# Attention scores as three 65-row matmuls instead of two stacked ones, with the bias as a matmul

## The chip, the cores and the metric

The kernel runs on one core of a Trainium2 chip. The metric is the device time of one execution in microseconds (us), the lower the better. A measurement of this kernel tells about 0.2% (8 us).

## What is computed

Eight layers in one launch on 1250 rows of 512 features: four graph layers and four feed-forward layers, each added to x behind a layer norm. Two of the feed-forward layers, L0_ffn and L3_ffn, are transformer blocks: layer norm, attention with 8 heads of 64 features over all 1250 rows, output projection, router and experts. L3_ffn's query and key projections have a bias, L0_ffn's have none. The part that matters, in short:

```python
for h in range(8):                                  # each of the two attentions
    q, k = x @ wq[h] + bq[h], x @ wk[h] + bk[h]     # 1250 x 64 (bq, bk in L3_ffn alone)
    p = softmax(q @ k.T / 8, axis=-1)               # 1250 x 1250
    ctx[:, 64 * h:64 * h + 64] = p @ v[h]
```

## The kernel before, in words

`attention` runs twice, from `transformer`. The 1250 rows are T = 10 tiles of P = 125, and a row of 1250 columns is three chunks `CH` of 500, 500 and 250, one PSUM bank each. All query and key values are split into a high part in the reduced type f32r and a low part, the rest, so that products of f32r matmuls come close to fp32.

For head h, `project` on TensorE makes Q and K of the head together as a 128-partition result (Q above, K below): 12 matmuls a chunk, three (`three`) for each of the four 128-row slices of x. `take_projections` brings them to SBUF. ScalarE writes, per chunk, the high parts Q1[0:64], K1[0:64] and K2[0:64]; VectorE, after the third of these, writes K1[64:128] (low part of K), Q2[0:64] (low part of Q) and Q1[64:128] (Q again). So Q1 is Q's high part twice, K1 is K's high part over its low part, Q2 is Q's low part with the row of negated maxima as row 64, and K2 is K's high part with a row of ones.

`score` (line 787) makes plain scores of the next head, in PSUM banks 6 and 7, from which VectorE's `maxima` (line 955) takes each row's maximum. `minus_max` turns the ten columns of negated maxima into a row by small matmuls (line 813), and ScalarE's `take_row` copies it to Q2[64]. `score_t` (lines 795 and 796) makes the transposed scores less the maximum, in banks 3 to 5, with two matmuls per chunk: K1 by Q1 over 128 rows, K2 by Q2 over 65 rows. ScalarE takes the exponential (line 893) into PT, and `times_v` (line 804) multiplies by V with a block of ones beside it, in fp32, accumulating over the ten tiles in banks 0 to 2. Each such product shows as two passes.

The order is written by hand in `schedule` and is the same on the three engines. Tile t of head h is: three `score_t` of head h, mixed with three `score` of head h + 1, and `times_v` of tile t - 1. Behind the tenth tile stands `between`: the last `times_v`, `minus_max(h + 1)`, and `project(h + 2)`, which writes banks 3 to 5. The first tile of the next head waits until ScalarE and VectorE have taken this projection (`qk_hi`, `qk_lo`) and the row (`row_hi`). VectorE's `finish` of the head before (a reciprocal of 64 x 250 and a multiply, lines 969 and 971) lies in tiles 0 to 4; `split_hi` and `split_lo`, the split of the next weights, lie at tile 5. Head 0 has a longer entry: projection of head 0, all its maxima mixed with the projection of head 1, then the row. Heads 6 and 7 project nothing further, and head 7 makes no scores of a next head.

Where there is a bias, SyncE loads it as a column (`bcol`, 128 values, one in each partition), ScalarE adds it in its copies (Identity with bias, line 871), and VectorE in `rest` (line 924) and in the copy of Q (line 937). Without one these are lines 872, 925 and 940.

Of the kernel before, what the change touches and what calls it, by code (L numbers as in the profile page):

```python
# [6 lines left out]
N = 1250  # L7
# [674 lines left out]
def attention(nc, k, x1, w_qk, b_qk, Vall, ctxT, room):  # L682
# [11 lines left out]
    with ExitStack() as ctx:  # L694
# [11 lines left out]
        bias = b_qk is not None  # L706
        bcol = sb("b_cols", [128, 2])
        LOADS = 32 if bias else 16
        Q1, Q2 = sb("Q_hi_twice", [128, 2, N], f32r), sb("Q_lo_max", [DH + 1, 2, N], f32r)
        K1, K2 = sb("K_hi_lo", [128, 2, N], f32r), sb("K_hi_one", [DH + 1, 2, N], f32r)  # L710
# [10 lines left out]
        negm_ready, inv_ready, norm_out = (sem(n) for n in ("negm_ready", "inv_ready", "norm_out"))  # L721
# [4 lines left out]
        ROW = [ps[DH:DH + 1, SQ, 0:500], ps[DH:DH + 1, SQ + 1, 0:500], ps[0:1, SQ, 0:250]]  # L726

# [24 lines left out]
        with nc.Block() as block:  # L752
            @block.sync
            def _(sp):
                def load_weights(h, wait):
                    sp.wait_ge(w_split, wait)
                    sp.dma_start(wraw[:, :, :], w_qk[bass.ds(h, 1)].rearrange("o p c n -> p (o c) n"))\
                        .then_inc(w_in, 16)
                    if bias:
                        sp.dma_start(bcol[:, bass.ds(h % 2, 1)], b_qk[bass.ds(h, 1)].rearrange("o p n -> p (o n)")).then_inc(w_in, 16)  # L760
# [5 lines left out]
            def _(pe):  # L766
                pe.sem_inc(pv_done, 1)
                pe.wait_ge(ones_set, 2)

                def project(h, between=lambda: None):  # L770

                    pe.wait_ge(w_split, h + 2)
                    for n, (c0, cn) in enumerate(CH):
                        o = ps[:, ST + n, 0:cn]
                        for c in range(C):
                            mm = three(pe, o, (wph[:, c, :], wpl[:, c, :]), [x[:, c, c0:c0 + cn] for x in x1],
                                       c == 0, c == C - 1)
# [12 lines left out]
                def score_t(h, j, t, n):  # L790
# [3 lines left out]
                    o = ps[0:P, ST + n, 0:cn]  # L794
# [51 lines left out]
                pe.wait_ge(qk_hi, 9)  # L846
                pe.wait_ge(qk_lo, 9)
# [12 lines left out]
            def _(act):  # L860
# [54 lines left out]
            def _(v):  # L915
# [1200 lines left out]
```

## Time and profile before

| | us |
|---|---|
| median of three runs | 3899.15 |
| lowest and highest | 3894.93 and 3900.6 |
| the profiled execution, its time and its span | 3900.6 and 3898.9 |
| PE (TensorE matmul) busy | 2943.6 (75%) |
| PEld (weight loads) busy | 1988.3 (51%) |
| DVE (VectorE) busy | 1631.0 (42%) |
| ACT (ScalarE) busy | 808.3 (21%) |
| first attention, from and to | 930 and 1378 |
| attention with bias, from and to | 3144 and 3597 |

Shares of busy time are means over stages with different limits; what the two attentions wait for is read from their own stretches. The duration that the timeline gives a matmul contains its latency, and the next one starts before it ends; so the time that a matmul takes of TensorE is read from the distance between two starts. PEclk is the granted clock of TensorE as a share of 2.4 GHz: 1.00 is 2.4 and 0.50 is 1.2 GHz.

### The profile page before, as it was taken

What the parts mean: (1) busy time and instruction counts of PE and PEld (TensorE: products, weight loads), DVE (VectorE), ACT (ScalarE), POOL (GpSimd) and SP (SyncE); (2) the same over time, 40 slices, a digit from 0 to 9 for tenths busy, and PEclk for the clock granted to TensorE, in tenths of its full rate; (3) what the DMA queues carried; (4) which work ended last, traced back from release to release, by engine and by line L of the source; (5) the groups of instructions that cost most, each with busy time, mean ns of one, the idle gap of its engine ahead of it and who ended that gap; (6) DMA issues with size and microseconds to landing.
All of it is one profiled execution on the core that took longest, in us unless ns stands there. A gap on an engine that the chain in (4) does not pass through costs nothing. (4 is left out here: it accounts for less than half of the span.)

```text
span 3898.9 us, 41895 instructions
## 1 busy us (share of the span) xinstructions
PE 2943.6 (75%) x12919; PEld 1988.3 (51%) x12920; DVE 1631.0 (42%) x3241; ACT 808.3 (21%) x1669; POOL 187.3 (5%) x215
## 2 busy tenths in 40 slices
PE   5888739976999972998578589965865688898735
PEld 3555516555666641665264266653643556665523
DVE  6777651134566532343523601030132346565323
ACT  1222310103444410111201211110111124443100
POOL 0000000000000003111100000001010000000033
PEclk9999869998999975998788799967977899999767
DMA  6000270200000005996420300005322000000054
GB/s 244 2 0 0 49 220 13 51 22 9 6 6 3 0 3 151 307 312 198 115 108 2 80 6 11 1 1 166 122 70 51 25 11 4 5 3 0 1 171 131
DMA packets 123973, 261.27 MB, mean 67 GB/s; under 512 B 40586, under 2 KB 41818, under 8 KB 122587
## 3 DMA queue, kind: packets, MB, share of 16 engines
q1 hardware_dynamic: 47643, 122.34, 10.3%
q10 hardware_dynamic: 46848, 92.38, 7.3%
q0 software_dynamic: 29376, 45.16, 4.0%
q8 instruction: 63, 1.03, 0.1%
q14 instruction: 43, 0.35, 0.0%
HBM read 185.71 MB, written 74.02 MB: 67 GB/s over the span
## 5 line engine op out<-in xcount | busy, mean ns | idle before, releaser
L804 PE MATMUL ps<-probs,V 125*128 125x500 f32 (+1 forms) x960 | 376.9, 514 | 0.0
L955 DVE TENSOR_REDUCE mx<-ps 125x1 f32<-125x500 f32 (+1 forms) x480 | 269.8, 588 | 170.0 <-PE ps L787 167.4
L893 ACT ACTIVATE probs<-ps 125x500 f32<-125x500 f32 (+1 forms) x480 | 230.9, 517 | 373.8 <-PE ps L796 363.4
L243 PE MATMUL ps<-onehot_src,onehot_dst 125*128 x1200 | 259.5, 356 | 42.3 <-DVE onehot_dst L219 16.1
L218 DVE TENSOR_SCALAR onehot_src<-iota,src_f 125x1250 f16 x400 | 218.2, 545 | 113.4 <-PE ps L243 100.7
L795 PE MATMUL ps<-Q_hi_twice,K_hi_lo 128*125 128x500 f32 (+1 forms) x480 | 208.7, 435 | 61.2 <-DVE Q_hi_twice L937 32.2
L787 PE MATMUL ps<-K_hi_lo,Q_hi_twice 128*125 128x500 f32 (+1 forms) x480 | 219.5, 464 | 16.0 <-DVE mx L955 7.3
L1377 PE MATMUL ps<-w2s,hT 128*78 128x512 f32 (+1 forms) x480 | 218.1, 601 | 3.6 <-ACT hT L1402 3.6
L804 PEld LDWEIGHTS ps<-probs,V 125*128 125x128 f32 x960 | 164.0, 192 | 105.9 <-issue 105.0
L1442 DVE COPY yb<-ps 78x512 f32<-78x512 f32 (+1 forms) x100 | 68.8, 688 | 348.4 <-PE ps L1377 270.3
L243 PEld LDWEIGHTS ps<-onehot_src,onehot_dst 125*128 x1200 | 121.7, 102 | 173.7 <-issue 118.7
L633 PE MATMUL ps<-w,xT 128*125 128x512 f32 x400 | 177.2, 606 | 32.7 <-PEq L1663 28.7
L1357 PE MATMUL ps<-ident,xb 78*128 78x78 f32 (+1 forms) x400 | 50.1, 265 | 193.9 <-DMA xb<-buf 166.4
L796 PE MATMUL ps<-Q_lo_max,K_hi_one 65*125 65x500 f32 (+1 forms) x480 | 182.4, 382 | 0.0
L1402 ACT ACTIVATE hT<-ps,b1s 128x78 f32<-128x78 f32 (+1 forms) x240 | 66.6, 342 | 465.2 <-PE ps L1368 436.6
L412 PE MATMUL ps<-ident,xn 125*128 125x125 f32 x280 | 46.5, 348 | 153.8 <-DVE xn L386 153.8
L1368 PE MATMUL ps<-xbT,room 128*128 128x78 f32 (+1 forms) x1280 | 160.1, 287 | 0.5 <-issue 0.5
L969 DVE RECIPROCAL room<-room 64x250 f32<-64x250 f32 x80 | 136.8, 1710 | 54.8 <-ACT room L902 52.4
L1357 PEld LDWEIGHTS ps<-ident,xb 78*128 78x128 f32 (+1 forms) x400 | 37.8, 148 | 236.6 <-DMA xb<-buf 149.7
L1368 PEld LDWEIGHTS ps<-xbT,room 128*128 128x128 f32 x1280 | 156.5, 204 | 2.2 <-issue 2.2
L787 PEld LDWEIGHTS ps<-K_hi_lo,Q_hi_twice 128*125 128x125 f32 x480 | 99.8, 208 | 90.9 <-DVE mx L955 51.4
L633 PEld LDWEIGHTS ps<-w,xT 128*125 128x125 f32 x400 | 76.4, 192 | 130.5 <-issue 130.5
(341 smaller groups left out, 4681.8 us busy)
## 6 DMA issues: line engine op xcount, KB each, us to landing
room<-in_L_ffn_w_p ACTq DMA_DIRECT2D x72, 512.0 KB, 5.6
w2s<-in_L_ffn_w ACTq DMA_DIRECT2D x72, 512.0 KB, 6.6
buf<-zeros SPq DMA_DIRECT2D x37, 512.0 KB
slabs<-ah_spill SPq DMA_DIRECT2D x20, 585.9 KB
xb<-buf SPq DMA_DIRECT2D x64, 156.0 KB
yb<-yb POOLq DMA_DIRECT2D x64, 156.0 KB, 6.6
xb<-buf SPq DMA_DIRECT2D x36, 250.0 KB
tv<-in_L_ffn_tv_W_p SPq DMA_DIRECT2D x2, 4096.0 KB
```

Source lines behind the costliest of these rows:

```text
L218: v.tensor_scalar(ohs[:, slot, :].rearrange("p o n -> p (o n)"), io16[:, 0:N], sF[:, bass.ds(tile, 1)], None, ALU.is_equal)
L243: mm_ = pe.matmul(ps[:, 3 * half + c, 0:cn], ohd[:, slot, :].rearrange("p o n -> p (o n)"), ohs[:, slot, c0:c0 + cn].rearrange("p o n -> p ...
L633: mm = pe.matmul(k.ps[0:P, i % 8, :], lhsT[:, c, P * i:P * i + P], w[:, c, :], start=(c == 0), stop=(c == C - 1))
L787: pe.matmul(ps[0:P, SQ + cc % 2, 0:cn], Q1[:, j, P * t:P * t + P], K1[:, j, c0:c0 + cn], start=True, stop=True).then_inc(s_done, 1)
L795: pe.matmul(o, K1[:, j, P * t:P * t + P], Q1[:, j, c0:c0 + cn], start=True, stop=False)
L796: pe.matmul(o, K2[:, j, P * t:P * t + P], Q2[:, j, c0:c0 + cn], start=False, stop=True)\
L804: mm = pe.matmul(ps[:, ACC + n, 0:cn], V[:, t, :], PT[:, t % 2, c0:c0 + cn], start=(t == 0), stop=(t == T - 1))
L893: act.activation(PT[:, t % 2, c0:c0 + cn], ps[0:P, ST + n, 0:cn], ACT.Exp, scale=SCALE).then_inc(p_out, 1)
L955: v.tensor_reduce(mx[:, t, n:n + 1], ps[0:P, SQ + cc % 2, 0:cn], AX.X, ALU.max)\
L969: v.reciprocal(inv[:, m % 2, :], cu[DH:128, c0:c0 + PIECE]).then_inc(inv_ready, 1)
L1368: mm = pe.matmul(ps[:, 4 * s + 1, R * m:R * m + R], w1s[:, w, c, 128 * m:128 * m + 128], xbT[:, s, parity, c, :], start=(c == 0), stop=(c ...
L1377: mm = pe.matmul(ps[0:R, 4 * s + 2, :], hT[:, s, m, :], w2s[:, w, m, :], start=(m == 0), stop=(m == FC - 1))
```

## The change

The stacked tiles Q1, Q2, K1 and K2 are replaced by two pairs of 65-row tiles: QT and KT, high and low, each with its 64 features and one row more. Row 64 of KT is ones (high) and zeros (low); row 64 of QT is the row of negated maxima, now split like the rest, so VectorE gets a `take_row` of its own with a semaphore `row_lo`. `score_t` calls `three`: high by high, high by low, low by high, each over 65 rows. `score` takes the high parts alone, over 64 rows (before, K's low part was in it). `take_projections` is two copies on ScalarE and two subtractions on VectorE per chunk. The bias is loaded as one row, split into bh and bl, and added in `project` by two one-row matmuls per chunk against a row of ones; the copies and subtractions carry no bias. Two more memsets stand at the start of VectorE's queue.

```diff
-        bcol = sb("b_cols", [128, 2])
-        Q1, Q2 = sb("Q_hi_twice", [128, 2, N], f32r), sb("Q_lo_max", [DH + 1, 2, N], f32r)
-        K1, K2 = sb("K_hi_lo", [128, 2, N], f32r), sb("K_hi_one", [DH + 1, 2, N], f32r)
+        braw = sb("b_raw", [1, 128])
+        bh, bl = pair("b", [1, 128])
+        one = sb("one_r", [1, 500], f32r)
+        QT, KT = pair("QT", [DH + 1, 2, N]), pair("KT", [DH + 1, 2, N])
...
-                        sp.dma_start(bcol[:, bass.ds(h % 2, 1)], b_qk[bass.ds(h, 1)].rearrange("o p n -> p (o n)")).then_inc(w_in, 16)
+                        sp.dma_start(braw[:, :], b_qk[bass.ds(h, 1), :]).then_inc(w_in, 16)
...
@@ TensorE: project
+                        if bias:
+                            pe.matmul(o, bh[:, :], one[0:1, 0:cn], start=False, stop=False)
+                            pe.matmul(o, bl[:, :], one[0:1, 0:cn], start=False, stop=True).then_inc(proj_done, 1)
@@ TensorE: score
-                    pe.matmul(ps[0:P, SQ + cc % 2, 0:cn], Q1[:, j, P * t:P * t + P], K1[:, j, c0:c0 + cn],
-                              start=True, stop=True).then_inc(s_done, 1)
+                    pe.matmul(ps[0:P, SQ + cc % 2, 0:cn], QT[0][0:DH, j, P * t:P * t + P],
+                              KT[0][0:DH, j, c0:c0 + cn], start=True, stop=True).then_inc(s_done, 1)
@@ TensorE: score_t
-                    pe.matmul(o, K1[:, j, P * t:P * t + P], Q1[:, j, c0:c0 + cn], start=True, stop=False)
-                    pe.matmul(o, K2[:, j, P * t:P * t + P], Q2[:, j, c0:c0 + cn], start=False, stop=True)\
-                        .then_inc(st_done, 1)
+                    three(pe, ps[0:P, ST + n, 0:cn], [x[:, j, P * t:P * t + P] for x in KT],
+                          [x[:, j, c0:c0 + cn] for x in QT], True, True).then_inc(st_done, 1)
@@ TensorE: tiles, t == 0
-                            ready = h * 9 + 18 if has_next else H * 9
+                            ready = h * 6 + 12 if has_next else H * 6
                             pe.wait_ge(qk_hi, ready)
                             pe.wait_ge(qk_lo, ready)
                             pe.wait_ge(row_hi, h * 3 + 3)
+                            pe.wait_ge(row_lo, h * 3 + 3)
@@ ScalarE: split_hi, take_projections
+                        act.activation(bh[:, :], braw[:, :], ACT.Copy).then_inc(w_hi, 1)
...
-                        rounded(Q1[0:DH, j, c0:c0 + cn], ps[0:DH, ST + n, 0:cn], bq).then_inc(qk_hi, 1)
-                        rounded(K1[0:DH, j, c0:c0 + cn], ps[DH:128, ST + n, 0:cn], bk).then_inc(qk_hi, 1)
-                        rounded(K2[0:DH, j, c0:c0 + cn], ps[DH:128, ST + n, 0:cn], bk).then_inc(qk_hi, 1)
+                        act.activation(QT[0][0:DH, j, c0:c0 + cn], ps[0:DH, ST + n, 0:cn], ACT.Copy)\
+                            .then_inc(qk_hi, 1)
+                        act.activation(KT[0][0:DH, j, c0:c0 + cn], ps[DH:128, ST + n, 0:cn], ACT.Copy)\
+                            .then_inc(qk_hi, 1)
@@ VectorE: set-up, take_projections, split_lo, take_row
-                v.memset(K2[DH:DH + 1, :, :].bitcast(fp32), 1.0).then_inc(ones_set, 1)
+                v.memset(KT[0][DH:DH + 1, :, :].bitcast(fp32), 1.0).then_inc(ones_set, 1)
+                v.memset(KT[1][DH:DH + 1, :, :].bitcast(fp32), 0.0).then_inc(ones_set, 1)
                 v.memset(V[:, :, DH:128], 1.0).then_inc(ones_set, 1)
+                v.memset(one[:, :].bitcast(fp32), 1.0).then_inc(ones_set, 1)
+
+                def take_projections(h, j):
+                    for n, (c0, cn) in enumerate(CH):
+                        v.wait_ge(qk_hi, h * 6 + (2 * n + 2))
+                        v.tensor_tensor(QT[1][0:DH, j, c0:c0 + cn], ps[0:DH, ST + n, 0:cn],
+                                        QT[0][0:DH, j, c0:c0 + cn].bitcast(fp32), ALU.subtract).then_inc(qk_lo, 1)
+                        v.tensor_tensor(KT[1][0:DH, j, c0:c0 + cn], ps[DH:128, ST + n, 0:cn],
+                                        KT[0][0:DH, j, c0:c0 + cn].bitcast(fp32), ALU.subtract).then_inc(qk_lo, 1)
...
-                        rest(K1[DH:128, j, c0:c0 + cn], ps[DH:128, ST + n, 0:cn],
-                             K1[0:DH, j, c0:c0 + cn].bitcast(fp32), bk).then_inc(qk_lo, 1)
-                        rest(Q2[0:DH, j, c0:c0 + cn], ps[0:DH, ST + n, 0:cn],
-                             Q1[0:DH, j, c0:c0 + cn].bitcast(fp32), bq).then_inc(qk_lo, 1)
-                        if bias:
-                            v.tensor_scalar(Q1[DH:128, j, c0:c0 + cn], ps[0:DH, ST + n, 0:cn], bq, None, ALU.add)\
-                                .then_inc(qk_lo, 1)
-                        else:
-                            v.tensor_copy(Q1[DH:128, j, c0:c0 + cn], ps[0:DH, ST + n, 0:cn]).then_inc(qk_lo, 1)
...
+                        v.tensor_tensor(bl[:, :], braw[:, :], bh[:, :].bitcast(fp32), ALU.subtract)
...
+                def take_row(h, j):
+                    for n, (c0, cn) in enumerate(CH):
+                        v.wait_ge(row_hi, h * 3 + (n + 1))
+                        v.tensor_tensor(QT[1][DH:DH + 1, j, c0:c0 + cn], ROW[n],
+                                        QT[0][DH:DH + 1, j, c0:c0 + cn].bitcast(fp32), ALU.subtract)\
+                            .then_inc(row_lo, 1)
@@ VectorE: between, and once before schedule
                         take_v(h + 1)
+                        take_row(h + 1, 1 - j)
...
                 take_projections(1, 1)
+                take_row(0, 0)
```

## Rows read from the trace of the kernel before

**Rows 1.** The page's costliest groups: busy us, mean ns; idle before, releaser.

```profile
L955 DVE TENSOR_REDUCE mx<-ps 125x1 f32<-125x500 f32 (+1 forms) x480 | 269.8, 588 | 170.0 <-PE ps L787 167.4
...
L969 DVE RECIPROCAL room<-room 64x250 f32<-64x250 f32 x80 | 136.8, 1710 | 54.8 <-ACT room L902 52.4
...
L796 PE MATMUL ps<-Q_lo_max,K_hi_one 65*125 65x500 f32 (+1 forms) x480 | 182.4, 382 | 0.0
```

**Rows 2.** Timeline of TensorE, tile 5 of a head: start us, duration us.

```profile
3373.72 0.57 PE L795 MATMUL ps<-Q_hi_twice,K_hi_lo 128*125 128x500 f32 x1
3374.13 0.39 PE L796 MATMUL ps<-Q_lo_max,K_hi_one 65*125 65x500 f32 x1
...
3375.27 0.28 PE L795 MATMUL ps<-Q_hi_twice,K_hi_lo 128*125 128x250 f32 x1
...
3375.50 1.00 PE L804 MATMUL ps<-probs,V 125*128 125x500 f32 x2
...
3377.54 0.57 PE L795 MATMUL ps<-Q_hi_twice,K_hi_lo 128*125 128x500 f32 x1
```

**Rows 3.** Tile 4: from:to, length, busy us of PE, PEld, DVE, ACT, POOL.

```profile
3369.89:3373.72 3.83, 3.83 (x18) 2.58 (x16) 3.66 (x6) 1.45 (x3) 0.00 (x0) 1.00 0.00 0
```

**Rows 4.** Timeline across the stall after a projection, without and with bias.

```profile
1022.23 0.58 ACT L872 ACTIVATE Q_hi_twice<-ps 64x500 fp32r<-64x500 f32 x1 [1.05 <-PE ps L732]
...
1023.32 0.57 ACT L872 ACTIVATE K_hi_one<-ps 64x500 fp32r<-64x500 f32 x1
...
1026.94 0.41 DVE L940 CAST Q_hi_twice<-ps 64x250 fp32r<-64x250 f32 x1
...
1027.67 0.78 PE L795 MATMUL ps<-Q_hi_twice,K_hi_lo 128*125 128x500 f32 x1 [4.09 <-DVE Q_hi_twice L940]
...
3349.03 0.73 DVE L937 TENSOR_SCALAR Q_hi_twice<-ps,b_cols 64x500 fp32r<-64x500 f32 x1
```

**Rows 5.** TensorE's waits, first and biased attention: total us, times, longest.

```profile
PE ps L795 <- DVE Q_hi_twice L940: 26.4, 7, 4.1
...
PE ps L787 <- DVE Q_hi_twice L940: 3.9, 1, 3.9
...
PE ps L795 <- DVE Q_hi_twice L937: 32.2, 7, 4.7
...
PE ps L795 <- ACT Q_lo_max L886: 1.2, 1, 1.2
```

**Rows 6.** Busy us in stretches; the granted clock is third from the end.

```profile
1090.04:1105.83 15.79, 15.79 (x62) 10.13 (x61) 14.88 (x21) 6.30 (x13) 0.00 (x0) 1.00 0.00 1
1026.60:1030.00 3.40, 2.33 (x6) 1.90 (x7) 1.40 (x3) 0.59 (x1) 0.00 (x0) 0.50 0.00 0
1030.00:1033.40 3.40, 3.40 (x11) 2.85 (x10) 2.76 (x3) 1.68 (x4) 0.00 (x0) 0.50 0.00 0
1027.67:1035.86 8.19, 8.19 (x25) 5.98 (x25) 5.75 (x9) 3.11 (x6) 0.00 (x0) 0.65 0.00 0
3518.89:3527.20 8.31, 8.31 (x25) 6.18 (x25) 5.85 (x9) 3.11 (x6) 0.00 (x0) 0.63 0.00 0
1035.86:1062.72 26.86, 26.86 (x108) 18.23 (x106) 20.09 (x30) 10.63 (x22) 0.00 (x0) 1.00 0.03 10
```

**Rows 7.** Two shorter stalls in the experts' stage, and the clock behind each.

```profile
2751.20 1.07 PE L1357 MATMUL ps<-ident,xb 125*128 125x125 f32 x8 [1.95 <-issue]
...
2769.34 1.07 PE L1357 MATMUL ps<-ident,xb 125*128 125x125 f32 x8 [2.44 <-issue]
...
2751.20:2755.00 3.80, 3.45 (x29) 3.22 (x30) 1.26 (x2) 0.00 (x0) 0.00 (x0) 1.00 0.94 349
2770.80:2774.10 3.30, 3.30 (x15) 3.30 (x16) 0.48 (x1) 0.00 (x0) 0.00 (x0) 0.50 0.91 305
```

**Rows 8.** VectorE's start of the two attention stages.

```profile
930.78 2.14 DVE L919 MEMSET K_hi_one<- 1x2500 f32 x1 [32.30 <-PEq L477]
...
3148.81 0.69 DVE L944 TENSOR_TENSOR w_lo<-room,w_hi 128x512 fp32r<-128x512 f32 x1 [0.78 <-ACT w_hi L867]
```

More of the change, by code:

```diff
@@ L720, in attention @@
         s_out, p_out, qk_lo, ctx_out = (sem(n) for n in ("s_out", "p_out", "qk_lo", "ctx_out"))
-        negm_ready, inv_ready, norm_out = (sem(n) for n in ("negm_ready", "inv_ready", "norm_out"))
+        row_lo, negm_ready, inv_ready, norm_out = (sem(n) for n in ("row_lo", "negm_ready", "inv_ready",
+                                                                    "norm_out"))
         max_steps = sem("max_steps")
@@ L726, in attention @@
         ROW = [ps[DH:DH + 1, SQ, 0:500], ps[DH:DH + 1, SQ + 1, 0:500], ps[0:1, SQ, 0:250]]
+        bias = b_qk is not None
+        LOADS = 32 if bias else 16
         def three(pe, out, l, r, start, stop):
@@ L767, in _ @@
                 pe.sem_inc(pv_done, 1)
-                pe.wait_ge(ones_set, 2)
+                pe.wait_ge(ones_set, 4)
                 def project(h, between=lambda: None):
@@ L776, in project @@
                             mm = three(pe, o, (wph[:, c, :], wpl[:, c, :]), [x[:, c, c0:c0 + cn] for x in x1],
-                                       c == 0, c == C - 1)
-                            if c == C - 1:
+                                       c == 0, c == C - 1 and not bias)
+                            if c == C - 1 and not bias:
                                 mm.then_inc(proj_done, 1)
                             between()
+                        if bias:
+                            pe.matmul(o, bh[:, :], one[0:1, 0:cn], start=False, stop=False)
+                            pe.matmul(o, bl[:, :], one[0:1, 0:cn], start=False, stop=True).then_inc(proj_done, 1)
                 def score(h, j, cc):
@@ L845, in _ @@
                 project(0)
-                pe.wait_ge(qk_hi, 9)
-                pe.wait_ge(qk_lo, 9)
+                pe.wait_ge(qk_hi, 6)
+                pe.wait_ge(qk_lo, 6)
                 todo = iter(range(3 * T))
@@ L885, in take_row @@
                         act.wait_ge(row_done, h * 3 + (n + 1))
-                        act.activation(Q2[DH:DH + 1, j, c0:c0 + cn], ROW[n], ACT.Copy).then_inc(row_hi, 1)
+                        act.activation(QT[0][DH:DH + 1, j, c0:c0 + cn], ROW[n], ACT.Copy).then_inc(row_hi, 1)
                 def tiles(h, j, those, has_next, has_second):
@@ L917, in _ @@
                 v.sem_inc(norm_out, 1)
-                v.memset(K2[DH:DH + 1, :, :].bitcast(fp32), 1.0).then_inc(ones_set, 1)
+                v.memset(KT[0][DH:DH + 1, :, :].bitcast(fp32), 1.0).then_inc(ones_set, 1)
+                v.memset(KT[1][DH:DH + 1, :, :].bitcast(fp32), 0.0).then_inc(ones_set, 1)
                 v.memset(V[:, :, DH:128], 1.0).then_inc(ones_set, 1)
-                def rest(out, psum, hi, b):
-                    if bias:
-                        return v.scalar_tensor_tensor(out, psum, b, hi, ALU.add, ALU.subtract)
-                    return v.tensor_tensor(out, psum, hi, ALU.subtract)
@@ L927, in take_projections @@
-                def take_projections(h, j):
-                    bq, bk = bcol[0:DH, j:j + 1], bcol[DH:128, j:j + 1]
-                    for n, (c0, cn) in enumerate(CH):
-                        v.wait_ge(qk_hi, h * 9 + (3 * n + 3))
-                        rest(K1[DH:128, j, c0:c0 + cn], ps[DH:128, ST + n, 0:cn],
-                             K1[0:DH, j, c0:c0 + cn].bitcast(fp32), bk).then_inc(qk_lo, 1)
-                        rest(Q2[0:DH, j, c0:c0 + cn], ps[0:DH, ST + n, 0:cn],
-                             Q1[0:DH, j, c0:c0 + cn].bitcast(fp32), bq).then_inc(qk_lo, 1)
-                        if bias:
-                            v.tensor_scalar(Q1[DH:128, j, c0:c0 + cn], ps[0:DH, ST + n, 0:cn], bq, None, ALU.add)\
-                                .then_inc(qk_lo, 1)
-                        else:
-                            v.tensor_copy(Q1[DH:128, j, c0:c0 + cn], ps[0:DH, ST + n, 0:cn]).then_inc(qk_lo, 1)
@@ L942, in split_lo @@
-                def split_lo(h):
-                    v.wait_ge(w_hi, h + 1)
+                v.memset(one[:, :].bitcast(fp32), 1.0).then_inc(ones_set, 1)
[6 more added lines that the diff above has]
+                                        KT[0][0:DH, j, c0:c0 + cn].bitcast(fp32), ALU.subtract).then_inc(qk_lo, 1)
@@ L944, in split_lo @@
+                def split_lo(h):
+                    parts = 2 if bias else 1
+                    v.wait_ge(w_hi, h * parts + parts)
+                    if bias:
+                        v.tensor_tensor(bl[:, :], braw[:, :], bh[:, :].bitcast(fp32), ALU.subtract)
                     v.tensor_tensor(wpl[:, :, :], wraw[:, :, :], wph[:, :, :].bitcast(fp32), ALU.subtract)\
```

9 lines of the change are left out of this document (1 added, 8 removed).

## The prediction, made before the change was run

> **What bounds the kernel now.** I read the costliest groups first [rows 1], then TensorE's timeline inside one head of the attention [rows 2], the busy time of a tile and of the starts of heads [rows 3, 6], the stall between two heads [rows 4], the list of waits [rows 5], and the granted clock around stalls [rows 6, 7]. Only the two attention stages change: about 930 to 1378 us (first transformer, no bias) and 3144 to 3597 us (last transformer, with bias), 8 heads of 10 row tiles each.
>
> In a tile TensorE does not rest: 500-wide pieces of a score matmul start (3375.27 - 3374.13) / 5 = 0.228 us apart, 250-wide ones (3375.50 - 3375.27) / 2 = 0.115 us, and the tile repeats after 3377.54 - 3373.72 = 3.82 us [rows 2]. Six pieces of 500 and three of 250 are 6 x 0.228 + 3 x 0.115 = 1.71 us; the other 2.11 us are the six fp32 passes of probabilities by V. The sum is the period, and the window of the tile before it (tile 4) shows PE busy 3.83 of 3.83 us [rows 3]. There VectorE is busy 3.66 us, because the reciprocal of the head before lies in tiles 0 to 4 [rows 1, 3]: it is nearly a second bound there, and not in tiles 5 to 9.
>
> Between heads TensorE stands still. After its last projection matmul it waits for ScalarE's three copies and VectorE's three operations per chunk, 4.09 us in the first attention [rows 4]; the waits give seven such stops of up to 4.1 us there and seven of up to 4.7 us in the biased one, and one of 3.9 us after the first projection [rows 5]. The clock then falls: 0.50, the 1.2 GHz level, from 1026.6 to 1033.4 us, 1.00 or 2.4 GHz again in the tiles behind [rows 6]. Tiles 0 and 1 of a head together take 8.19 and 8.31 us in the first and last of twelve such starts [rows 6] (mean of the twelve 8.27), tiles 2 to 8 26.86 us, 3.84 each.
>
> **The change part by part.** (1) A transposed score piece is three matmuls of at most 65 rows in place of two (128 and 65 rows). Added: 16 heads x 10 tiles x (500 + 500 + 250 columns). The five starts counted above take in 65-row and 128-row matmuls (lines 796, 795, 787) at one pitch [rows 2], so rows of contraction do not price them. 160 x (2 x 0.228 + 0.115) = 160 x 0.571 = **+91.4 us**. PE has nothing idle in a tile, so all of it is on the path; the lone score for the maxima drops from 128 to 64 rows and costs the same. The rule for this in the Trainium skill, TensorE: Matmul & The Clock Gate, section Back-to-back issue gap, is columns / 2.4 GHz plus 2.5 ns: an estimate by it is 211 and 107 ns a piece and 84.6 us for this term, which would make the sum 3957; the rows show 0.228 and 0.115 us in place.
>
> (2) The stall between heads. Now, after chunk 2 is projected: ScalarE 1022.23 to 1023.89, VectorE from then to 1027.35 in six operations, TensorE at 1027.67 [rows 4]. After: two copies (ends about 1023.42), two subtractions of 0.71 us pitch to 24.87, two of about 0.43 to 25.74, TensorE at about 1026.05. Saved 1.6 us. With bias VectorE's 500-wide operation is 0.73 us [rows 4], the wait 4.7 us; plain copies and subtractions give the same 2.5 us, less 0.23 because two bias matmuls of chunk 3 cover it: 2.4 us saved. Seven times each (six between heads, one after the first projection; behind that the maxima of head 0 keep VectorE the bound, so it is passed on in full): 7 x 1.6 + 7 x 2.4 = **-28.0 us**. The seventh wait of each list, before head 0's first tile, is VectorE's nine operations behind the maxima; it loses three and gains the three row subtractions: 0 and -0.5 us.
>
> (3) Bias by matmul: six one-row matmuls per head, 4 x 0.228 + 2 x 0.115 = 1.14 us if a one-row matmul streams as line 796 does (nearest row). Seven of eight projections lie on the path, one partly at the low clock; head 1's is among the VectorE-bound maxima: **+8.5 us**. Bounds: 4 (partly hidden) and 16 (all at 1.2 GHz).
>
> (4) The starts of heads. Work of tiles 0 (three score_t matmuls and one of score a piece, no V product) and 1 becomes, at 2.4 GHz, 4 x 0.571 + (3.82 + 0.571) = 6.67 us. With no clock drop VectorE holds tile 1: third maximum at about 3.0, reciprocal 1.71 [rows 1], multiply 0.41 like the 64 x 250 operation of [rows 4], maximum 0.7, to 5.9, then 1.35 of V products: 7.25. With the low clock for 3.4 us, half as long as in [rows 6]: about 8.6. As long as now: 9.5. The shorter stall is 2.2 to 2.5 us. Stalls near that size, in the experts' stage: after 2.44 us the clock is 0.50, after 1.95 us it stays 1.00 [rows 7]. Mine lie nearer the first. So I take a drop in most heads, shorter than now: 8.5 us, against 8.27 + 2 x 0.571 = 9.41 already charged: 12 x 0.91 = **-11 us** (0 to -26).
>
> (5) VectorE-bound tiles: in every second head tiles 2 to 5 take 15.79 us, 3.95 each instead of 3.83 [rows 6]; at 4.39 us TensorE alone decides. Six such heads give up 6 x 4 x 0.1 = **-2.5 us**.
>
> (6) Set-up: another memset of 2500 columns (2.14 us [rows 8]) and one of 500 (about 0.43 by the same rate) stand ahead of take_v and split_lo in VectorE's queue, and the first projection waits for split_lo. 2.6 us in the first attention; in the biased one VectorE idled 0.78 us ahead of split_lo [rows 8], so some 2.0 us (1.8 to 2.6): **+4.6 us**.
>
> (7) Rest: head 7's first tile now waits for VectorE's last row subtraction behind ScalarE's last row copy (stall 1.2 us [rows 5] plus about 0.45, twice), added matmuls at the low clock in head 0, -0.5 from (2): **+1.2 us**. At nothing: split of the 128-element bias (ScalarE and VectorE idle beside tile 5), VectorE's three row subtractions between heads, 0.4 to 0.7 us each, which end before the 5 us of chunk 1 projection do (without that cover 1.8 us a head, 22 us in all), and the bias load, one row for 128 four-byte ones, waited for by no tile.
>
> Sum: 91.4 - 28.0 + 8.5 - 11 - 2.5 + 4.6 + 1.2 = +64. The profiled execution took 3900.6 us (span 3898.9), the highest of three with median 3899.15; I forecast **3964 us**, 3955 to 3971 if the pattern is right.
>
> **The rivals.** *The clock holds.* The shorter stalls drop it no more: 12 x (8.5 - 7.25) = 15 us less, 3949. For it: the 1.95 us gap. Against: 2.44 us drops it. *The clock stays down as long as now:* 12 x (9.5 - 8.5) more, 3976. For it: a gap of 2.44 us drops it like one of 4 us. Against: it works again 1.6 us sooner. *VectorE hides the new matmuls* in tiles 1 to 4 of six heads per layer: 48 x 0.571 = 27 us less, 3937. For: 3.66 of 3.83 us busy; against: PE's pieces alone fill the period. *Each matmul streams at the page's gap:* 3957. *The row subtractions are late:* 22 us more, 3986. *Faster than before:* a matmul of 64 or 65 rows at less than a 128-row one. All four matmuls of a piece are now short, 4 x 91.4 = 366 us in all; the time turns below 3900 once they run 17% cheaper, 0.189 us for 500 columns, and at half price, with tiles 1 to 4 held at VectorE's 3.83 us, it would be near 3815. Against it: line 796's pitch. That splitting adds no matmul, because the stacked form issued three anyway, is excluded by the rows: one of 795 and one of 796 per piece.
>
> **How the numbers follow.** Chances: forecast pattern 0.50, clock holds 0.16, clock as now 0.18, hidden by VectorE 0.06, shorter gap 0.04, late rows 0.03, cheap short matmuls 0.03. 3944 to 3984 takes in the first, second, third and fifth with the bounds of (3) and (4). A measurement tells some 0.2%, 8 us, from no change. Slower 0.95; within 0.2% 0.02 (several savings at their ends together); faster 0.03.
>
> **What would show it.** Right: tiles 2 to 8 of a head at 4.39 to 4.40 us with PE full; stall 2.5 us (2.2 with bias); tiles 0 and 1 near 8.5 us; first projection 2.6 us later; six one-row matmuls at the 500- and 250-column pitch. Wrong: a period nearer 3.9 in tiles 1 to 4 (VectorE hid it), a 64-row matmul with a shorter pitch, a stall still at 4 us with VectorE's row subtraction as its releaser, or no low clock after the stalls.

## The result, and the profile after

The changed kernel takes 4229.7 us median of four runs (4226.22 to 4233.83), against 3899.06 us for the kernel before (four runs too): a ratio of 1.0851, 95% interval 1.0831 to 1.0871, so 331 us slower. The forecast was 3964 us, 3944 to 3984. The direction was right; the size was off by a factor of five, and the range missed it.

The page of the changed kernel first (span, busy shares and three of the costliest groups: busy us, mean ns, idle before). Its score matmul is line 792 (65 rows of [rows 1] had 382 ns), `three` is lines 732 to 734, V products are line 807.

```profile
span 4223.0 us, 42973 instructions
...
PE 3297.0 (78%) x13447; PEld 2078.6 (49%) x13448; DVE 1645.1 (39%) x3253; ACT 799.3 (19%) x1629; POOL 186.4 (4%) x215
...
L732 PE MATMUL ps<-QT_hi,KT_hi 65*125 65x500 f32 (+1 forms) x480 | 245.4, 511 | 35.5 <-DVE KT_lo L929 27.4
...
L792 PE MATMUL ps<-KT_hi,QT_hi 64*125 64x500 f32 (+1 forms) x480 | 238.9, 509 | 6.6 <-DVE KT_lo L929 4.1
...
L734 PE MATMUL ps<-QT_hi,KT_lo 65*125 65x500 f32 (+1 forms) x480 | 185.6, 387 | 0.0
```

The span grew by 324.1 us and PE's busy time by 353. The second and third matmul of `three`, over 65 rows, nearly keep the mean of [rows 1] (line 734: 387 ns), but the 64-row one and the 65-row one behind it show 509 and 511 ns. The timeline of one tile of the changed kernel, the counterpart of [rows 2], shows where the time goes (start us, duration us):

```profile
1104.46 0.57 PE L732 MATMUL ps<-QT_hi,KT_hi 65*125 65x500 f32 x1
1104.87 0.40 PE L733 MATMUL ps<-QT_lo,KT_hi 65*125 65x500 f32 x1
1105.10 0.39 PE L734 MATMUL ps<-QT_hi,KT_lo 65*125 65x500 f32 x1
1105.42 0.49 PE L792 MATMUL ps<-KT_hi,QT_hi 64*125 64x500 f32 x1
1105.83 0.49 PE L732 MATMUL ps<-QT_hi,KT_hi 65*125 65x500 f32 x1
1106.16 0.39 PE L733 MATMUL ps<-QT_lo,KT_hi 65*125 65x500 f32 x1
...
1110.00 0.58 PE L732 MATMUL ps<-QT_hi,KT_hi 65*125 65x500 f32 x1
```

The tile repeats after 1110.00 - 1104.46 = 5.54 us, where 4.39 was forecast. 733 and 734 start 0.23 us apart, the pitch of [rows 2]. But 734 to 792 takes 0.32 us, 792 to the next 732 0.41, and 732 to 733 still 0.33. These three pitches are 1.06 us where three of 0.228 would be 0.68: one 64-row matmul among 65-row ones costs some 0.38 us more, in its own pitch and those around it. The weight loads (PEld) of the same pieces show what is lost:

```profile
1104.87 0.18 PEld L734 LDWEIGHTS ps<-QT_hi,KT_lo 65*125 65x125 f32 x1
1105.41 0.18 PEld L792 LDWEIGHTS ps<-KT_hi,QT_hi 64*125 64x125 f32 x1 [0.36 <-issue]
1105.83 0.18 PEld L732 LDWEIGHTS ps<-QT_hi,KT_hi 65*125 65x125 f32 x1 [0.23 <-issue]
1105.94 0.19 PEld L733 LDWEIGHTS ps<-QT_lo,KT_hi 65*125 65x125 f32 x1
```

The load of line 734 starts at 1104.87, 0.23 us ahead of its matmul at 1105.10, so it is done when the matmul before it ends. The load of 792 starts at 1105.41 with its matmul (1105.42), and so does that of the 732 behind it (1105.83 and 1105.83). Here the Trainium skill has a rule that I did not weigh: TensorEngine Tiling (Array Packing), section Tiling Modes, Key Properties: "Mode switching requires drain". The page lists tiles of 64 rows as another configuration than the one of 128 rows. That a 64-row matmul for which the kernel asks no tiling is issued in that other mode is my inference; with it the trace agrees: the loads of the 64-row matmul and of the one behind it are the two that are not ahead.

The clock is the second thing. Stretches of the changed kernel (length, busy us of PE, PEld, DVE, ACT, POOL, granted clock third from the end), to set beside [rows 6]:

```profile
930.00:1537.00 607.00, 574.00 (x1892) 323.68 (x1891) 272.75 (x418) 175.29 (x344) 0.00 (x0) 0.88 0.01 4
1062.50:1076.20 13.70, 13.70 (x27) 6.79 (x26) 6.32 (x9) 3.11 (x6) 0.00 (x0) 0.50 0.00 0
1061.94:1076.70 14.76, 14.76 (x30) 7.48 (x31) 6.82 (x9) 3.11 (x6) 0.00 (x0) 0.54 0.00 0
1076.70:1082.24 5.54, 5.54 (x20) 2.89 (x19) 3.27 (x6) 1.55 (x3) 0.00 (x0) 1.00 0.00 0
```

After the stall that ends at 1061.94 us the clock is 1.2 GHz for 13.7 us, where it was 6.8 us before, and tiles 0 and 1 of this head take 14.76 us instead of 8.19 [rows 6]. The other starts are like it: the twelve of heads 1 to 6 take 13.4 to 15.8 us, mean 14.9, against 8.27 before. The mean clock over the first attention is 0.88. Before it was 0.94:

```profile
930.00:1378.10 448.10, 407.22 (x1648) 281.75 (x1648) 264.68 (x416) 176.74 (x367) 0.00 (x0) 0.94 0.02 5
```

At two levels of 0.5 and 1 that is 2 x 0.12 x 607 = 146 us at the low level, against 2 x 0.06 x 448 = 54.

### The profile page after: what moved, and what is told of

Its sections match the earlier page's. It is cut to its first block and busy times, and to the rows that moved or that the text cites. A ratio compares the mean times of both kernels' runs of the same rounds, so it can differ in the third digit from the quotient of the medians.

```text
span 4223.0 us, 42973 instructions
## 1 busy us (share of the span) xinstructions
PE 3297.0 (78%) x13447; PEld 2078.6 (49%) x13448; DVE 1645.1 (39%) x3253; ACT 799.3 (19%) x1629; POOL 186.4 (4%) x215
## 3 DMA queue, kind: packets, MB, share of 16 engines
q8 instruction: 65, 1.06, 0.1%
## 5 line engine op out<-in xcount | busy, mean ns | idle before, releaser
L948 DVE TENSOR_REDUCE mx<-ps 125x1 f32<-125x500 f32 (+1 forms) x480 | 281.8, 591 | 468.9 <-PE ps L792 467.6
L807 PE MATMUL ps<-probs,V 125*128 125x500 f32 (+1 forms) x960 | 424.8, 561 | 0.0
L893 ACT ACTIVATE probs<-ps 125x500 f32<-125x500 f32 (+1 forms) x480 | 246.7, 518 | 644.8 <-PE ps L734 644.1
L732 PE MATMUL ps<-QT_hi,KT_hi 65*125 65x500 f32 (+1 forms) x480 | 245.4, 511 | 35.5 <-DVE KT_lo L929 27.4
L792 PE MATMUL ps<-KT_hi,QT_hi 64*125 64x500 f32 (+1 forms) x480 | 238.9, 509 | 6.6 <-DVE KT_lo L929 4.1
L792 PEld LDWEIGHTS ps<-KT_hi,QT_hi 64*125 64x125 f32 x480 | 97.5, 209 | 240.3 <-DVE mx L948 138.0
L733 PE MATMUL ps<-QT_lo,KT_hi 65*125 65x500 f32 (+1 forms) x480 | 185.8, 387 | 0.0
L734 PE MATMUL ps<-QT_hi,KT_lo 65*125 65x500 f32 (+1 forms) x480 | 185.6, 387 | 0.0
L732 PEld LDWEIGHTS ps<-QT_hi,KT_hi 65*125 65x125 f32 x480 | 97.6, 203 | 122.9 <-issue 103.4
```

What stands on the lines that cost most here:

```text
L732: pe.matmul(out, l[0], r[0], start=start, stop=False)
L733: pe.matmul(out, l[0], r[1], start=False, stop=False)
L734: return pe.matmul(out, l[1], r[0], start=False, stop=stop)
L792: pe.matmul(ps[0:P, SQ + cc % 2, 0:cn], QT[0][0:DH, j, P * t:P * t + P], KT[0][0:DH, j, c0:c0 + cn], start=True, stop=True).then_inc(s_don ...
L807: mm = pe.matmul(ps[:, ACC + n, 0:cn], V[:, t, :], PT[:, t % 2, c0:c0 + cn], start=(t == 0), stop=(t == T - 1))
L893: act.activation(PT[:, t % 2, c0:c0 + cn], ps[0:P, ST + n, 0:cn], ACT.Exp, scale=SCALE).then_inc(p_out, 1)
```

## The experiments

The height of a matmul means here the rows of its contraction, the first number in 64*125. Theory A says that each change of height, between 64 rows or fewer and more than 64, costs TensorE time, since the next weights are not loaded ahead. Its rival B puts the time on the form of the change (three matmuls, new waits and copies), A2 on each 64-row matmul by itself. Code that a cut leaves out is marked by three dots.

**Only the score over 64 rows, in the kernel before.**

```diff
-                    pe.matmul(ps[0:P, SQ + cc % 2, 0:cn], Q1[:, j, P * t:P * t + P], K1[:, j, c0:c0 + cn],
+                    pe.matmul(ps[0:P, SQ + cc % 2, 0:cn], Q1[0:DH, j, P * t:P * t + P], K1[0:DH, j, c0:c0 + cn],
```

> The kernel before with one thing of the change: the lone score for the maxima takes 64 rows (Q high by K high) in place of 128. Theory A (a 64-row matmul between matmuls of 65 to 128 rows costs at each change of height, because the next weights are not loaded ahead): in the trace after the change a tile takes 5.55 us where 4.40 was forecast, 1.15 us or 0.38 us per score; so here tiles go from 3.83 to about 4.98 us, 420 scores outside head 0's entry x 0.38 = +161 us, and the low clock behind each stall grows as after the change, another 60 to 110 us: 4120 to 4170 us. Theory B (the three-matmul form, the new waits or the changed copies slow TensorE, the height of the score does not): 3899 us within 10.

Measured: 4135.4 us, ratio 1.0589 (1.0554 to 1.0625). No instruction was added; one matmul in three became half as tall, and the kernel got 232 us slower than the kernel before, which measured 3903.3 us beside it. In its timeline line 787 is the score, and its two neighbours are 65- and 128-row matmuls:

```profile
1095.80 0.39 PE L796 MATMUL ps<-Q_lo_max,K_hi_one 65*125 65x500 f32 x1
1096.12 0.49 PE L787 MATMUL ps<-K_hi_lo,Q_hi_twice 64*125 64x500 f32 x1
1096.54 0.50 PE L795 MATMUL ps<-Q_hi_twice,K_hi_lo 128*125 128x500 f32 x1
1096.88 0.39 PE L796 MATMUL ps<-Q_lo_max,K_hi_one 65*125 65x500 f32 x1
```

0.32, 0.42 and 0.34 us in and around the 64-row matmul, as after the change. The start of head 1, and a tile at 2.4 GHz:

```profile
1052.19:1065.56 13.37, 13.37 (x25) 6.13 (x25) 6.97 (x9) 3.11 (x6) 0.00 (x0) 0.51 0.00 0
1095.39:1100.37 4.98, 4.98 (x18) 2.43 (x16) 1.78 (x3) 1.55 (x3) 0.00 (x0) 1.00 0.00 0
```

4.98 us a tile against 3.83 [rows 3], which is 1.15 for three scores or 0.38 each, and 13.37 us for tiles 0 and 1. B is out: nothing of the changed form is in this kernel.

**The score over 65 rows, in the changed kernel.** Row 64 of Q's high tile is zeroed for it, so that the score is the same number.

```diff
-                    pe.matmul(ps[0:P, SQ + cc % 2, 0:cn], QT[0][0:DH, j, P * t:P * t + P],
-                              KT[0][0:DH, j, c0:c0 + cn], start=True, stop=True).then_inc(s_done, 1)
+                    pe.matmul(ps[0:P, SQ + cc % 2, 0:cn], QT[0][0:DH + 1, j, P * t:P * t + P],
+                              KT[0][0:DH + 1, j, c0:c0 + cn], start=True, stop=True).then_inc(s_done, 1)
...
+                v.memset(QT[0][DH:DH + 1, :, :].bitcast(fp32), 0.0).then_inc(ones_set, 1)
...
                     if has_second:
+                        v.memset(QT[0][DH:DH + 1, j, :].bitcast(fp32), 0.0).then_inc(zeroed, 1)
                         take_projections(h + 2, j)
...
```

> The changed kernel with the lone score over 65 rows in place of 64; row 64 of Q's high tile is set to zero ahead of each projection (a 1250-column memset on VectorE beside the projection, and one of 2500 columns more at the start), so the score is the same number. Theory A: no change of height is left but the bias's one-row matmuls; tiles at 4.40 us, low clock as short as forecast: 3964 + 2 to 5 us for the memsets = about 3967 us (3945 to 3990). Theory B: no change, about 4230 us.

Measured: 4025.3 us, ratio 1.0307 (1.0280 to 1.0333): one row more in one matmul gives back 204 us. But theory A asked for 3967. Tiles 0 and 1 of head 1, the low clock in them, and a later tile:

```profile
1037.58:1048.62 11.04, 11.04 (x31) 7.83 (x31) 7.06 (x9) 3.11 (x6) 0.00 (x0) 0.57 0.00 0
1039.10:1049.30 10.20, 10.20 (x26) 7.15 (x25) 7.23 (x10) 2.53 (x6) 0.00 (x0) 0.50 0.00 0
1079.75:1084.15 4.40, 4.40 (x20) 3.09 (x19) 2.13 (x5) 1.55 (x3) 0.00 (x0) 1.00 0.02 4
```

The later tile is 4.40 us, which the forecast had. What is left over lies at the start of heads: 1.2 GHz for 10.2 us after a stall of 2.50 us, longer than the 6.8 us that followed the 4.09 us stall before. The twelve starts take 9.7 to 12.3 us, mean 10.9. So a second cause was open, and it is not a change of height.

**The 64-row score twice.**

```diff
+                    pe.matmul(ps[0:P, SQ + cc % 2, 0:cn], QT[0][0:DH, j, P * t:P * t + P],
+                              KT[0][0:DH, j, c0:c0 + cn], start=True, stop=True)
                     pe.matmul(ps[0:P, SQ + cc % 2, 0:cn], QT[0][0:DH, j, P * t:P * t + P],
```

> The changed kernel with each lone 64-row score issued twice in a row, same operands, same result. Theory A (the change of height costs, not the matmul): the second one costs only its stream, 0.228 and 0.115 us, 140 tiles x 0.571 = +80 us, with the low clock +90 to 110: about 4330 us. Theory A2 (each 64-row matmul is slow by itself, 0.61 us a piece): 420 x 0.57 = +240 us and more, about 4480 us or above.

Measured: 4446.8 us, ratio 1.1376 (1.1339 to 1.1414), 217 us above the changed kernel: between the two forecasts, so the total alone decides nothing. The timeline does (792 and 794 are the two scores):

```profile
1138.55 0.39 PE L734 MATMUL ps<-QT_hi,KT_lo 65*125 65x500 f32 x1
1138.87 0.49 PE L792 MATMUL ps<-KT_hi,QT_hi 64*125 64x500 f32 x1
1139.20 0.39 PE L794 MATMUL ps<-KT_hi,QT_hi 64*125 64x500 f32 x1
1139.52 0.49 PE L732 MATMUL ps<-QT_hi,KT_hi 65*125 65x500 f32 x1
```

From 734 to the next 732 it is 0.97 us with two scores, against 1105.83 - 1105.10 = 0.73 us with one: the second costs 0.24 us, about one pitch, as A says and not 0.6 as A2 says. Tiles at 2.4 GHz took 6.1 us, 0.56 more, which makes 140 x 0.56 = 78 us. The rest of the 217 us is the clock: tiles at 1.2 GHz take 11.15 us here and they are many (in the first attention the low level lasted 37.5 us behind a stall). The mean granted clock of the whole program, over four runs each, is 0.82 here and 0.85 in the changed kernel. With the two levels 0.5 and 1, 2 x (1 - clock) x span makes that 1579 and 1285 us at 1.2 GHz, and half of the difference, an estimate of what it costs, is 147 us.

**Two of the three scores side by side.**

```diff
                         for n in range(3):
                             score_t(h, j, t, n)
-                            if has_next and n < 2:
-                                score(h + 1, 1 - j, 3 * t + n)
+                        if has_next:
+                            score(h + 1, 1 - j, 3 * t)
+                            score(h + 1, 1 - j, 3 * t + 1)
```

> The changed kernel with the first two scores of a tile behind one another after the three transposed pieces, in place of one after each of the first two pieces: two changes of height fewer per tile, same matmuls. Theory A: 140 tiles x 0.38 = -54 us, and the clock comes back sooner, -10 to -30: about 4155 us. Theory A2 (by the matmul) and B: no change, 4230 us, or some us more where ScalarE or VectorE now wait.

Measured: 4168.2 us, ratio 1.0671 (1.0642 to 1.0701), 62 us less than the changed kernel, with the same matmuls. Two of the six changes of a tile are gone; a tile (up to its last score; x2 is the pair):

```profile
1103.72 0.57 PE L732 MATMUL ps<-QT_hi,KT_hi 65*125 65x500 f32 x1
...
1105.70 0.71 PE L792 MATMUL ps<-KT_hi,QT_hi 64*125 64x500 f32 x2
1106.35 1.10 PE L807 MATMUL ps<-probs,V 125*128 125x500 f32 x2
1107.38 0.38 PE L792 MATMUL ps<-KT_hi,QT_hi 64*125 64x250 f32 x1
```

The tile repeats after 5.15 us against 5.54. A predicted 0.38 less. For the whole A had about 4155 us, A2 and B no change, so A holds again.

**All score matmuls over 128 rows.** Theory C: short matmuls let the clock come back later. The tiles of the kernel with the 65-row score, against which this cut is shown, get rows 65 to 127, zero for Q and ones in K's high part, so they add nothing.

```diff
-        QT, KT = pair("QT", [DH + 1, 2, N]), pair("KT", [DH + 1, 2, N])
+        QT, KT = pair("QT", [128, 2, N]), pair("KT", [128, 2, N])
...
-                    pe.matmul(ps[0:P, SQ + cc % 2, 0:cn], QT[0][0:DH + 1, j, P * t:P * t + P],
-                              KT[0][0:DH + 1, j, c0:c0 + cn], start=True, stop=True).then_inc(s_done, 1)
+                    pe.matmul(ps[0:P, SQ + cc % 2, 0:cn], QT[0][:, j, P * t:P * t + P],
+                              KT[0][:, j, c0:c0 + cn], start=True, stop=True).then_inc(s_done, 1)
...
+                v.memset(QT[1][DH:128, :, :].bitcast(fp32), 0.0).then_inc(ones_set, 1)
...
```

> The changed kernel with all four matmuls of a piece over 128 rows: the tiles of Q and K get rows 65 to 127 of constants whose products are zero (Q's are zero, K's high ones), the lone score as well. With 65 rows everywhere the tiles took the forecast 4.39 us, but the run took 4025 us, and the low clock behind the stalls lasted 7 to 14 us, although the stall had shrunk to 2.5 us. Theory C (matmuls over 65 rows let the clock come back later than matmuls over 128 rows): low clock back to 3 to 7 us a head, total low time in the two attentions from 189 to about 100 us, half of it saved, plus 2 x 4 us for the memsets: 3975 to 3990 us. Theory D (the clock follows something else, as the order or the stalls): 4025 to 4035 us.

Measured: 3984.1 us, ratio 1.0218 (1.0202 to 1.0234): 41 us less than with 65 rows, in spite of one long memset more in each attention. The start of head 1 and its clock:

```profile
1038.88:1046.99 8.11, 8.11 (x31) 6.20 (x31) 5.89 (x9) 3.09 (x6) 0.00 (x0) 0.79 0.00 0
1040.30:1043.70 3.40, 3.40 (x12) 2.84 (x11) 2.56 (x4) 1.30 (x4) 0.00 (x0) 0.50 0.00 0
1043.80:1047.20 3.40, 3.40 (x16) 2.26 (x15) 3.21 (x6) 1.22 (x3) 0.00 (x0) 1.00 0.00 0
```

1.2 GHz for 3.4 us, then 2.4 GHz, and 8.11 us for tiles 0 and 1. Behind the same stall of 2.50 us the same number of columns in the same order brought the clock back after 3.4 us with 128 rows and after 10.2 with 65. The added rows change no result, as their products are zero.

One stall could be chance, but the others say the same. With 128 rows the twelve starts take 7.3 to 9.0 us, mean 8.0, where 65 rows took 10.9. The clock over the first attention, 65 rows first, then 128:

```profile
930.00:1430.70 500.70, 465.92 (x1888) 329.19 (x1888) 278.30 (x425) 173.98 (x343) 0.00 (x0) 0.91 0.02 5
930.00:1414.40 484.40, 442.67 (x1888) 314.19 (x1888) 279.29 (x426) 173.98 (x343) 0.00 (x0) 0.96 0.02 5
```

Over the whole program, as the mean of four runs each, 2 x (1 - clock) x span gives 1183 us at 1.2 GHz with 65 rows and 1071 with 128; the kernel before has 1078 (seven runs) and the changed one 1285. Half of 1183 - 1071 is 56 us, an estimate near the 41 us measured, in which the memset more is contained.

**The second matmul of the kernel before over 128 rows.**

```diff
-        Q1, Q2 = sb("Q_hi_twice", [128, 2, N], f32r), sb("Q_lo_max", [DH + 1, 2, N], f32r)
-        K1, K2 = sb("K_hi_lo", [128, 2, N], f32r), sb("K_hi_one", [DH + 1, 2, N], f32r)
+        Q1, Q2 = sb("Q_hi_twice", [128, 2, N], f32r), sb("Q_lo_max", [128, 2, N], f32r)
+        K1, K2 = sb("K_hi_lo", [128, 2, N], f32r), sb("K_hi_one", [128, 2, N], f32r)
...
-                v.memset(K2[DH:DH + 1, :, :].bitcast(fp32), 1.0).then_inc(ones_set, 1)
+                v.memset(K2[DH:128, :, :].bitcast(fp32), 1.0).then_inc(ones_set, 1)
+                v.memset(Q2[DH:128, :, :].bitcast(fp32), 0.0).then_inc(ones_set, 1)
```

> The kernel before with its second matmul of a piece over 128 rows in place of 65 (Q's low and K's high tile with rows of zeros and ones that add nothing), nothing else but a memset of 2500 columns more. Theory C: the low clock behind the stalls of the first attention falls from 6.8 to 3.4 us in some heads; VectorE holds part of it, so -5 to -15 us, +4 for the memsets: 3885 to 3900 us. Theory D: +4 us.

Measured: 3895.6 us, ratio 0.9984 (0.9974 to 0.9993). The sign fits C, and D's +4 us lies outside the interval; the size is at the limit of what can be told.

**A third matmul in the kernel before.** The 128-row one is issued twice.

```diff
+                    pe.matmul(o, K1[:, j, P * t:P * t + P], Q1[:, j, c0:c0 + cn], start=True, stop=True)
                     pe.matmul(o, K1[:, j, P * t:P * t + P], Q1[:, j, c0:c0 + cn], start=True, stop=False)
```

> The kernel before with a third matmul per transposed piece and nothing else: the 128-row one is issued twice, the second overwriting the first. It is the term of +91.4 us by itself, without changes of height or short matmuls. If a matmul costs TensorE 0.228 and 0.115 us and nothing hides it: tiles at 4.40 us, +91 us, less what VectorE-bound tiles and starts of heads take up (3 to 8 us): 3983 to 3992 us. If VectorE hid it in tiles 1 to 4: 3960 us.

Measured: 3986.3 us, ratio 1.0219 (1.0199 to 1.0238), +84 us against 3902.2 for the kernel before beside it. The start of head 1 and a later tile:

```profile
1033.57:1042.37 8.80, 8.42 (x31) 6.13 (x31) 5.80 (x9) 3.10 (x6) 0.00 (x0) 0.81 0.00 0
1046.77:1051.17 4.40, 4.40 (x21) 3.09 (x19) 3.71 (x6) 1.55 (x3) 0.00 (x0) 1.00 0.00 0
```

4.40 us a tile: the forecast's largest term by itself is right. The tile shown is tile 3, beside which VectorE's reciprocal lies (VectorE is busy for 3.71 us), and it is as long as the others.

**The bias by matmul, alone.**

```diff
+                        if bias:
+                            pe.matmul(o, bh[:, :], one[0:1, 0:cn], start=False, stop=False)
+                            pe.matmul(o, bl[:, :], one[0:1, 0:cn], start=False, stop=True).then_inc(proj_done, 1)
...
```

> The kernel before with the bias alone changed: loaded as a row, split, added by two one-row matmuls per chunk; copies and subtractions without bias. Forecast terms: +8.5 us for the matmuls, -0.6 us a stall for cheaper copies and subtractions (7 x 0.6 = -4) and -0.23 each for what the last pair covers (-1.6): 3902 us. Theory A (a change of height costs): the pair of one-row matmuls takes 0.73 us of a 500-column chunk in place of 0.46, 0.7 us a head more, and the clock comes back no later: 3907 us.

Measured: 3908.4 us, ratio 1.0018 (1.0007 to 1.0029), 7 to 8 us more: nearer to A's 3907 than to 3902, though 5 us between the two are close to what can be told. The changed kernel's timeline shows the one-row matmuls (784, 785) behind the 128-row ones:

```profile
3431.19 0.38 PE L734 MATMUL ps<-x_hi,w_lo 128*128 128x500 f32 x1
3431.50 0.49 PE L784 MATMUL ps<-one_r,b_hi 1*128 1x500 f32 x1
3431.83 0.39 PE L785 MATMUL ps<-one_r,b_lo 1*128 1x500 f32 x1
3432.15 0.38 PE L732 MATMUL ps<-x_hi,w_hi 128*128 128x250 f32 x1
```

0.31, 0.33 and 0.32 us where 0.228 was assumed: 0.73 us a 500-wide chunk added instead of 0.46. The weight loads show the same pattern as at the 64-row score: those of 784 and of the 732 behind start with their matmuls (3431.50 and 3432.15), that of 785 0.22 us ahead.

**Less work in the stall.** ScalarE makes the second copies of Q high and K high out of SBUF, VectorE starts after ScalarE's second operation and has two per chunk.

```diff
-                        rounded(K2[0:DH, j, c0:c0 + cn], ps[DH:128, ST + n, 0:cn], bk).then_inc(qk_hi, 1)
+                        act.wait_ge(qk_hi, h * 12 + (4 * n + 2))
+                        act.activation(K2[0:DH, j, c0:c0 + cn], K1[0:DH, j, c0:c0 + cn].bitcast(fp32), ACT.Copy)\
+                            .then_inc(qk_hi, 1)
+                        act.activation(Q1[DH:128, j, c0:c0 + cn], Q1[0:DH, j, c0:c0 + cn].bitcast(fp32), ACT.Copy)\
+                            .then_inc(qk_hi, 1)
...
-                        v.wait_ge(qk_hi, h * 9 + (3 * n + 3))
+                        v.wait_ge(qk_hi, h * 12 + (4 * n + 2))
...
```

> The kernel before with work of the projection's taking moved: ScalarE makes the second copy of Q high and the second of K high out of SBUF, VectorE has two operations per chunk in place of three and starts after the second of ScalarE's four. Stall 4.0 and 4.65 us down to about 2.8 and 3.3 us: 14 x 1.25 = -17 us if the saving is passed on, and some more or less by the clock: 3875 to 3895 us. If what follows the stall is held by VectorE's maxima and reciprocal anyway: 3899 us.

Measured: 3880.9 us, ratio 0.9947 (0.9933 to 0.9961), 0.5% faster than the kernel before. TensorE's waits between heads in the first attention (total us, times, longest):

```profile
PE ps L795 <- DVE Q_lo_max L929: 18.6, 6, 3.2
```

3.1 us a stop in place of 4.0 [rows 5], where 2.8 was expected; the saving in time, 20 us, came out within what was expected.

**That and the padding together.**

```diff
-        Q1, Q2 = sb("Q_hi_twice", [128, 2, N], f32r), sb("Q_lo_max", [DH + 1, 2, N], f32r)
-        K1, K2 = sb("K_hi_lo", [128, 2, N], f32r), sb("K_hi_one", [DH + 1, 2, N], f32r)
+        Q1, Q2 = sb("Q_hi_twice", [128, 2, N], f32r), sb("Q_lo_max", [128, 2, N], f32r)
+        K1, K2 = sb("K_hi_lo", [128, 2, N], f32r), sb("K_hi_one", [128, 2, N], f32r)
...
+            @block.gpsimd
+            def _(pool):
+                pool.memset(Q2[DH:128, :, :].bitcast(fp32), 0.0).then_inc(ones_set, 1)
...
```

> Two things together on the kernel before: the taking of projections moved as in the run that measured 3881 us, and the padding of the second matmul of a piece to 128 rows (3896 us alone), its extra memset on GpSimd. If both savings add: 3900.5 - 19.7 - 4.9 - 4 (the memset off VectorE's queue) = 3872 us. If the shorter stall already had the clock's gain: 3881 us.

Measured: 3879.8 us, ratio 0.9944 (0.9929 to 0.9958), not to be told from the move alone. The sum of both savings, 3872 us, did not come: with the shorter stall the padding brings nothing that can be measured.

## Why the prediction was wrong, point by point

**The step that failed outright** is the last sentence of (1): "the lone score for the maxima drops from 128 to 64 rows and costs the same". The rows it was read from had 65- and 128-row matmuls side by side and no 64-row one, so the reading that rows of contraction do not price a matmul was extrapolated over a limit. The score over 64 rows alone costs 232 us in the kernel before, and 65 rows in its place give 204 us back in the changed one. At 2.4 GHz that is 5.54 - 4.40 = 1.14 us a tile; over the 140 tiles with a score some 160 us. The rest comes through the clock and through head 0's entry, where that head's own scores stand among the projection's 128-row matmuls: from 930 us to its first tile it is 58.9 us after the change, 47.3 with the 65-row score (a longer memset in it), 44.5 before.

**(4), the starts of heads, had the wrong sign.** The forecast was 8.5 us for tiles 0 and 1 and a saving of 11 us; the twelve starts took 14.9 us on average, 12 x 6.4 = 77 us above the forecast. The stall shrank as forecast, but the low clock got longer. Two things do that, and the runs tell them apart: without changes of height at the score it lasts 10.2 us behind the stall shown, and the starts take 10.9 us on average; with 128 rows 3.4 us and 8.0. With 128-row operands step (4) would about have held: 8.0 us there, 9.0 on average with the third matmul in the kernel before, behind its unchanged stall of 4.0 us. The rival "the clock stays down as long as now" went in the right direction, but no rival had it staying down longer than before, nor a matmul of 64 rows dearer than one of 128; the one rival on short matmuls had them cheaper.

**(1), the added matmuls,** held by themselves: tiles of 4.40 us and +84 us with the third matmul alone, which contain what starts of heads and VectorE-bound tiles take up; VectorE did not hide it in tile 3, where the reciprocal lies. The direction was forecast for a reason that held: with the 65-row score, without the cost of the 64-row one, the changed kernel is still slower, at 4025 us.

**(2), the stall,** held: forecast 2.5 us, measured 2.50 without bias. The rows (VectorE's two subtractions per chunk, then TensorE) and the waits of the changed kernel in the first attention:

```profile
1059.32 0.67 DVE L927 TENSOR_TENSOR QT_lo<-ps,QT_hi 64x500 fp32r<-64x500 f32 x1 [1.33 <-ACT KT_hi L880]
...
1061.17 0.42 DVE L929 TENSOR_TENSOR KT_lo<-ps,KT_hi 64x250 fp32r<-64x250 f32 x1
...
1061.94 0.46 PE L732 MATMUL ps<-QT_hi,KT_hi 65*125 65x500 f32 x1 [2.50 <-DVE KT_lo L929]
```

```profile
PE ps L732 <- DVE KT_lo L929: 15.0, 6, 2.5
PE ps L732 <- DVE w_lo L937: 8.8, 1, 8.8
PE ps L732 <- DVE QT_lo L960: 4.1, 2, 2.1
```

Six waits of 2.5 us are 15.0 in place of 26.4 for seven [rows 5]. One of the seven, 2.3 us, was head 0's, so the six between heads went from 24.1 to 15.0 us, 1.5 each where 1.6 was forecast. With bias the wait is 2.1 us at most in place of 4.7, some 2.6 saved where 2.4 was forecast. **(7), the row,** was a little small: the wait for `QT_lo` of line 960 is 2.1 us before head 7 where 1.2 plus 0.45 was forecast. That the three row subtractions between heads are hidden held.

**(6), set-up:** the wait before the first projection is 8.8 us against 5.7 before, +3.1 where 2.6 was forecast. **(3), the bias:** the forecast put a one-row matmul at the pitch of the 65-row one; the pair of a 500-wide chunk takes 0.27 us more, with the late weight loads of the 64-row score. The whole bias change alone measured 7 to 8 us where the forecast's terms make 3, within the bounds of (3).

**What is not separated:** how the 266 us between forecast and result divide exactly. From the runs, 4229.7 - 4025.3 = 204 us belong to the height of the score (clock included), 4025.3 - 3984.1 = 41 us to 65 rows instead of 128, and the last 20 us to the other terms. Each of the two experiments has one memset of 2500 columns more than the kernel it is compared with in each attention, and the wait before the first projection grows by it (8.8, 11.5 and 14.1 us); so some 5 us belong on top of 204 and of 41, and only some 10 us are left for the other terms. The kernel before measured 3899 to 3903 us beside these runs, so each share is known to some 5 us. That the late weight loads are the reason for the cost of a change of height, and not only its companion, is argued. Whether the low clock lasts longer with 64-row matmuls for their height, for the idle time around them or for both was not tried by itself; nor was any height between 65 and 128 rows.

## What to carry to other kernels

Before you shorten the contraction of one matmul in a stream, look whether it crosses 64 rows while its neighbours don't: here that cost 0.38 us for each matmul that stood alone (1.14 us for the three of a tile), more than the 0.228 us of a 500-column matmul itself. One row more, of zeros, took it away; putting two short ones side by side saved one of two such costs. And price a stall with what follows it: how fast the clock came back depended on how many rows the matmuls behind the stall use, 3.4 us with 128 against 10.2 with 65 in the start shown, at the same columns. Here a lower clock also followed the 64-row matmuls, so their price in the program was more than their price in a tile.

## What the runs showed of the hardware that was not expected

- A 64-row matmul between 65- to 128-row ones: 0.32, 0.41 and 0.33 us for the pitches before it, behind it and one further, against 0.228 each; its weight load and the next one start with their matmuls and not 0.23 us ahead. One-row matmuls behave alike (0.31 to 0.33 us).
- Weight loads for 65 and 128 rows go ahead of each other's matmuls: in the kernel before the 128-row load of line 787 starts at 3374.13, with the 65-row matmul in front of it and 0.22 us ahead of its own. The Trainium skill, TensorE: Matmul & The Clock Gate, Part 3, under What overlaps and what doesn't, has loads overlap running matmuls "only when row_grp differs". Here the load of line 734, over the same 65 rows from partition 0 as the running 733, is 0.23 us ahead. The measurement decides.
- Behind the same 2.50 us stall, 1.2 GHz lasted 13.7 us (64- and 65-row matmuls), 10.2 us (65 rows) and 3.4 us (128 rows, of which 63 add nothing). The other starts of heads differ in the same order: 14.9, 10.9 and 8.0 us on average.
